# One pipeline for cross attention and FFN tiles, arena laid out for early weight loads, in a two-layer decoder

## The edit

1. `dense_steps` puts cross attention's and FFN's tiles into one staged pipeline, so that the FFN stages of a tile run some tiles behind its cross stages instead of behind the whole phase. For the last batch of layer 1 the FFN's first stage is five tiles behind, for the others nine.
2. `layer_norm_stats` takes a range of tiles: the FFN's statistics come in groups of four tiles, in groups of two in the last phase.
3. The arena is laid out anew: what a phase needs first (`A`, the ternary gate and up weights, the fp4 gate and up weights) lies where the phase before has done with its memory early. Those loads are steps of their own (`x_load`, `b_load`, `f_load`) that wait by `first_clear`, and the second weights (`VO`, down) have waits of their own. The fp4 gate and up weights are loaded once and kept, not once a batch.
4. The last batch's layer-1 cross attention has its memory in `operands`, the buffers of the attention's queries and keys, free when all attention is done, and its normalised tiles in `xn_a`. Its steps still follow the whole of the list.
5. A few modelled costs by which `merged` spaces the steps are different.

The diff, cut to its core (left out are the places where the new views, waits and names are only used):

```diff
             yield ("b_down", b, t), 1265
-    yield ("b_begin", b), START_COST
-    yield from staged(NT, ((0, 0), (2, 2), (3, 2), (4, 3), (1, 1), (5, 3)), pieces)
-
-
-def ffn1_steps(b):
+    return pieces
+
+
+def ffn1_pieces(b):
     nk = -(-FF1 // P)
 
     def pieces(t, stage):
@@ -373,7 +378,7 @@
             yield ("f_norm", b, t), 0
         elif stage == 1:
             for i in range(4):
-                yield ("f_round", b, t, i), 150
+                yield ("f_round", b, t, i), 229
         elif stage == 2:
             yield ("f_T", b, t), 200
         elif stage in (3, 4):
@@ -384,24 +389,52 @@
         elif stage == 5:
             for i in range(4):
                 yield ("f_hround", b, t, i), 310
+            if t == NT - 1 and b + 2 < BATCH:
+                yield ("x_load", 1, b + 1), 0
         elif stage == 6:
             for k0 in range(0, nk, TPB):
                 yield ("f_hT", b, t, k0), 180
         else:
             for k in range(0, nk, 2):
                 yield ("f_down", b, t, k), 430 * min(2, nk - k)
-    yield ("f_begin", b), START_COST
-    yield from staged(NT, ((0, 0), (6, 4), (3, 2), (5, 3), (7, 4), (1, 0), (4, 2), (2, 1)), pieces)
+    return pieces
+
+
+def dense_steps(l, b):
+
+    last = is_last(l, b)
+    cross, ffn = cross_pieces(l, b), (ffn1_pieces if l else ffn0_pieces)(b)
+    group = 2 if last else 4
+
+    def pieces(t, stage):
+        if stage < 10:
+            yield from cross(t, stage)
+        elif stage == 10:
+            if t % group == group - 1:
+                yield ("f_begin" if l else "b_begin", b, t + 1 - group, t + 1), 300
+            if t == NT - 1 and not last:
+                yield ("f_load_down" if l else "b_load_down", b), 0
+        elif stage == 20:
+            if t == NT - 1:
+                yield ("b_load", b), 0
+        else:
+            yield from ffn(t, stage - 11)
+    if (l, b) in ((0, 0), (0, 1), (0, 2), (1, BATCH - 1)):
+        yield ("x_load", l, b), 0
+    yield ("x_begin", l, b), START_COST
+    if (l, b) == (1, 0):
+        yield ("f_load", b), 0
+    if last:
+        yield from staged(NT, ((0, 0), (1, 1), (2, 2), (5, 3), (3, 2), (6, 3), (4, 2), (10, 3), (11, 5), (17, 9), (14, 7), (16, 8), (18, 9), (12, 5), (15, 7), (13, 6)), pieces)
+    elif l:
+        yield from staged(NT, ((0, 0), (1, 1), (2, 2), (5, 3), (3, 2), (6, 3), (4, 2), (10, 4), (11, 9), (17, 13), (14, 11), (16, 12), (18, 13), (12, 9), (15, 11), (13, 10)), pieces)
+    else:
+        yield from staged(NT, ((0, 0), (1, 1), (2, 2), (5, 3), (3, 2), (20, 2), (6, 3), (4, 2), (10, 3), (11, 9), (13, 11), (14, 11), (15, 12), (12, 10), (16, 12)), pieces)
 
 
 def chained(*parts):
     for p in parts:
         yield from p
-
-
-def after_attention_steps(l, b):
-    yield from cross_steps(l, b)
-    yield from (ffn1_steps(b) if l else ffn0_steps(b))
 
 
...
@@ -409,23 +442,25 @@
     last0 = FRONT1 + VALUES + (NG - 1) * EXPS + (NG - 2) * MAXIMA + OUT
     round1 = FRONT1 + VALUES + NG * POWERS
     opening = VALUES + EXPS + 2 * MAXIMA
-    cross0, cross1, weights0, weights1, weights_fp4, ffn0, ffn1 = 78000, 48000, 58000, 11250, 43800, 47000, 94000
+    cross0, cross1, weights0, weights1, weights_fp4, ffn0, ffn1 = 78000, 48000, 58000, 14962, 43800, 47000, 94000
     phases = [(chained(opening_steps(), first_layer_steps(0)), opening + round0,
                chained(fold_steps(0, 3), ternary_steps()), weights0 - 3 * FOLD)]
     for b in range(1, BATCH):
         phases.append((first_layer_steps(b), round0 if b < BATCH - 1 else last0,
-                       after_attention_steps(0, b - 1), cross0 + ffn0))
+                       dense_steps(0, b - 1), cross0 + ffn0))
     phases[1] = (*phases[1][:2], chained(phases[1][2], fold_steps(1)), phases[1][3] + weights1)
     phases[2] = (*phases[2][:2], chained(phases[2][2], fp4_weight_steps()), phases[2][3] + weights_fp4)
-    phases.append((second_layer_steps(0), round1, after_attention_steps(0, BATCH - 1), cross0 + ffn0))
+    phases.append((second_layer_steps(0), round1, dense_steps(0, BATCH - 1), cross0 + ffn0))
     for b in range(1, BATCH):
-        phases.append((second_layer_steps(b), round1 if b < BATCH - 1 else NG * POWERS,
-                       after_attention_steps(1, b - 1), cross1 + ffn1))
+        if b < BATCH - 1:
+            phases.append((second_layer_steps(b), round1, dense_steps(1, b - 1), cross1 + ffn1))
     order = [step for step, _ in merged((front_steps(0, 0), FRONT0, 0.0, 1.0), (fold_steps(0, 0, 3), 3 * FOLD, 0.0, 1.0))]
     order += [("load", 0), ("load", 1)] + [step for step, _ in fold_steps(0, 3, 3)]
     for attention, cost_a, other, cost_b in phases:
         order += [step for step, _ in merged((attention, cost_a, 0.0, 1.0), (other, cost_b, 0.0, 1.0))]
-    order += [step for step, _ in after_attention_steps(1, BATCH - 1)]
+    order += [step for step, _ in merged((second_layer_steps(BATCH - 1), NG * POWERS, 0.0, 1.0),
+                                         (dense_steps(1, BATCH - 2), cross1 + ffn1, 0.0, 1.0))]
+    order += [step for step, _ in dense_steps(1, BATCH - 1)]
     return [s for s in order if s[0] != "pause"]
...
@@ -605,29 +640,34 @@
                     names = " ".join(f"d{i}" for i in range(len(shape)))
                     view = view.rearrange(f"p ({names}) -> p {names}", **{f"d{i}": s for i, s in enumerate(shape[1:], 1)})
                 views.append(view)
-            assert at <= ARENA, at
+            assert at <= arena.shape[1], at
             return views
 
         fold_raw, fold_cT, fold_KB, fold_VB, fold_wk, fold_wv, fold_wq, fold_wo, fold_stA, fold_stV = carve(
             ([BATCH, DC], F32), ([2, BATCH * M], F32), ([2, BATCH, 2, M], F32), ([2, 2, BATCH * M], F32),
             ([2, 2, P], F32), ([2, 2, P], F32), ([2, C], F32), ([2, C], F32), ([4, 4 * M], F32), ([4, 2, C], F32))
-        cross_mem = []
-        for l in range(2):
+        def cross_carved(l, arena):
             rows = XHEADS[l] * M
-            cross_mem.append(carve(([CC, rows], F32), ([-(-rows // P), C], F32), ([2, CC, P], F32), ([C], F32),
-                                   ([2, rows], F32), ([-(-rows // P), P], F32), ([2, XHEADS[l]], F32),
-                                   ([2, XHEADS[l]], F32)))
+            A, xT, VO, *others = carve(
+                ([CC, rows], F32), ([2, CC, P], F32), ([-(-rows // P), C], F32), ([C], F32), ([2, rows], F32),
+                ([-(-rows // P), P], F32), ([2, XHEADS[l]], F32), ([2, XHEADS[l]], F32), arena=arena)
+            return A, VO, xT, *others
+
+        freed = operands[:, :, :].rearrange("p a n -> p (a n)").bitcast(F32)
+        cross_mem = {(l, b): cross_carved(l, freed if is_last(l, b) else arena) for l in range(2) for b in range(BATCH)}
         TERN = FF0 * C // P
         tern_raw, tern_tmp, tern_bf, tern_s = carve(([3, TERN], F32), ([TERN], F32), ([TERN], BF16), ([8], F32))
-        b_xqf, b_xq, b_xT, b_sig, b_hid, b_gu, b_dn, b_hq, b_hT, b_sc = carve(
-            ([C], F32), ([2, C], BF16), ([2, CC, P], BF16), ([FF0], F32), ([2, FF0], F32), ([2, CC, FF0], BF16),
-            ([FF0 // P, C], BF16), ([2, FF0], BF16), ([FF0 // P, P], BF16), ([4, 8], F32))
+        b_gu, b_xq, b_xT, b_xqf, b_sig, b_hid, b_dn, b_hq, b_hT = carve(
+            ([2, CC, FF0], BF16), ([2, C], BF16), ([2, CC, P], BF16), ([C], F32), ([FF0], F32), ([2, FF0], F32),
+            ([FF0 // P, C], BF16), ([2, FF0], BF16), ([FF0 // P, P], BF16))
+        b_sc = sb("b_sc", [P, 4, 8])
         w4_raw, w4_q, w4_t1, w4_t2, w4_amax, w4_T = carve(
             ([2, FF1], F32), ([2, FF1], F32), ([2, FF1], F32), ([FF1], F32), ([2, 2, FF1 // BLK], F32), ([2, HALF], F32))
         NK1 = -(-FF1 // P)
-        f_gu, f_dn, f_xq, f_xT, f_xt2, f_hid, f_t2, f_sig, f_hT, f_amax, f_amax_h = carve(
-            ([CC, 2 * FF1], F32), ([NK1, C], F32), ([2, C], F32), ([2, CC, P], F32), ([C], F32), ([2, FF1], F32),
-            ([FF1], F32), ([FF1], F32), ([NK1, P], F32), ([2, C // BLK], F32), ([2, 2, FF1 // BLK], F32))
+        f_t2, f_sig, f_hid, f_dn, f_hT, _, f_gu, f_xq, f_xT, f_xt2, f_amax, f_amax_h = carve(
+            ([FF1], F32), ([FF1], F32), ([2, FF1], F32), ([NK1, C], F32), ([NK1, P], F32), ([64], F32),
+            ([CC, 2 * FF1], F32), ([2, C], F32), ([2, CC, P], F32), ([C], F32), ([2, C // BLK], F32),
+            ([2, 2, FF1 // BLK], F32))
 
         qk_dram = [[scratch(f"qk_dram{l}_{b}", (2, NG, 3, HG * D, T), BF16) for b in range(BATCH)] for l in range(2)]
...
+        PHASES += [(k, 1, b) for b in range(BATCH - 1) for k in ("cross", "ffn")]
+        PHASES += [("cross", 1, BATCH - 1), ("ffn", 1, BATCH - 1)]
         PHASE_OF = {p: i for i, p in enumerate(PHASES)}
-        loads_before = np.cumsum([0] + [{"cross": 64, "ffn": 32 if p[1:2] == (0,) else 48}.get(p[0], 0) if len(p) > 1 else 0
-                                        for p in PHASES])
-
-        def phase_w(*phase):
-            return int(loads_before[PHASE_OF[phase] + 1])
```

(171 more changed lines are left out.)

51 lines of the change are left out of this document (27 added, 24 removed).

## The program it belongs to

```python
def forward(x, ctx):                 # x (4, 1024, 256), ctx (4, 77, 192), float32
    # layer 0
    x = x + causal_alibi_softmax_attention(layernorm(x))      # 16 heads of 16
    x = x + cross_attention(layernorm(x), ctx)                # 16 heads of 64, 77 keys, + bo
    x = x + bitlinear_ffn(layernorm(x))                       # ternary weights, 8-bit rows, 1024 wide
    # layer 1
    x = x + gated_power_attention(layernorm(x))               # 16 heads of 16, degree 2
    x = x + cross_attention(layernorm(x), ctx)                # 8 heads of 64, 77 keys, + bo
    x = x + fp4_ffn(layernorm(x))                             # blocks of 16, 704 wide
    return x
# cross attention: softmax(q k^T / 8) v Wo + bo
# bitlinear_ffn:   bitlinear(silu(bitlinear(x, gate)) * bitlinear(x, up), down)
# fp4_ffn:         fp4(silu(fp4(x) fp4(gate)^T) * (fp4(x) fp4(up)^T)) fp4(down)^T
```

## Baseline

| | before |
|---|---|
| median of 3 runs | 2854.99 us |
| the profiled execution's own time | 2863.15 us |
| its span in the profile | 2861.9 us |
| TensorE (PE) busy | 2335.0 us (82%) |
| VectorE (DVE) busy | 1935.4 us (68%) |
| ScalarE (ACT) busy | 1397.9 us (49%) |
| GpSimd (POOL) busy | 699.8 us (24%) |
| mean DMA rate | 54 GB/s |

### Its profile

One profiled execution on the slowest core, in us unless ns is written; L12 is line 12 of the kernel. 1 busy time (PEld: TensorE's weight loads), 2 busy tenths in 40 slices (PEclk: granted clock), 3 DMA queues, 4 the chain that ended last, 5 costly groups with the idle time before them and its releaser, 6 DMA issues. The chain is left out here.

```text
span 2861.9 us, 41776 instructions
## 1 busy us (share of the span) xinstructions
PE 2335.0 (82%) x15518; PEld 1374.5 (48%) x15518; DVE 1935.4 (68%) x4866; ACT 1397.9 (49%) x2697; POOL 699.8 (24%) x896
## 2 busy tenths in 40 slices
PE   7797779978799676887888878887998698979767
PEld 4343445534455343444445544544655355645545
DVE  2755677697376878566856678667765685677667
ACT  4355344444434433343554657645764475656411
POOL 0010012000121002210023322344443354444323
PEclk9898899989899887898889979988989799989989
DMA  6545312111411123211212211121122222120000
GB/s 178 117 109 124 84 36 58 26 47 43 119 31 39 47 44 82 61 36 39 39 38 46 48 46 44 25 70 31 32 51 45 61 51 51 25 55 9 28 31 15
DMA packets 95368, 154.65 MB, mean 54 GB/s; under 512 B 12062, under 2 KB 79782, under 8 KB 88542
## 3 DMA queue, kind: packets, MB, share of 16 engines
q1 hardware_dynamic: 87358, 120.85, 19.0%
q0 software_dynamic: 7808, 31.13, 3.5%
HBM read 102.92 MB, written 49.02 MB: 53 GB/s over the span
## 5 line engine op out<-in xcount | busy, mean ns | idle before, releaser
L1788 ACT ACTIVATE prob<-bank 128x512 f32<-128x512 f32 x576 | 324.7, 601 | 352.2 <-PE bank L900 179.2
L1826 ACT ACTIVATE prob<-prob 128x512 f32<-128x512 f32 x576 | 340.9, 630 | 104.0 <-DVE prob L1396 102.5
L1342 DVE CUSTOM_DVE_ANT_0 bank<-bank,mask_qk 128x128 f32<-128x128 f32 (+3 forms) x512 | 244.1, 505 | 87.4 <-PE bank L880 86.8
L880 PE MATMUL bank<-SK,SQ 102*128 102x512 bf16 (+3 forms) x768 | 217.4, 355 | 82.3 <-DVE row_max L1342 15.2
L1089 PE MATMUL bank<-arena 128*128 128x385 f32 (+2 forms) x640 | 247.0, 512 | 35.2 <-DMA arena<-VO_dram 34.1
L2038 POOL TENSOR_TENSOR prob<-prob,Y 128x256 f32<-128x256 f32 (+1 forms) x320 | 204.2, 649 | 261.0 <-ACT prob L1826 257.6
L1117 PE MATMUL bank<-arena 128*128 128x256 f32 (+1 forms) x960 | 262.5, 400 | 4.0 <-ACT arena L1914 3.9
L897 PE MATMUL bank<-SQ,SK 105*128 105x512 bf16 (+3 forms) x768 | 231.6, 350 | 31.0 <-DVE row_max L1342 9.3
L819 PE MATMUL bank<-ident,arena 128*128 128x128 f32 (+4 forms) x772 | 133.7, 301 | 127.4 <-POOL arena L2082 45.2
L1396 DVE TENSOR_SCALAR prob<-bank 128x512 int32<-128x512 int32 x288 | 192.2, 681 | 49.7 <-PE bank L967 49.2
L1723 ACT ACTIVATE arena<-bank 128x256 f32<-128x256 f32 (+5 forms) x260 | 131.6, 511 | 172.2 <-PE bank L819 54.6
(11 more groups left out here) (206 smaller groups left out, 4566.9 us busy)
## 6 DMA issues: line engine op xcount, KB each, us to landing
qk_dram<-qk_parts SPq DMA_DIRECT2D x128, 192.0 KB, 2.8
SQ<-qk_dram SPq DMA_DIRECT2D x32, 384.0 KB
SK<-qk_dram SPq DMA_DIRECT2D x32, 384.0 KB
SQ<-qk_dram SPq DMA_DIRECT2D x32, 256.0 KB
SK<-qk_dram SPq DMA_DIRECT2D x32, 256.0 KB
A_dram<-arena SPq DMA_DIRECT2D x48, 154.0 KB
VO_dram<-arena SPq DMA_DIRECT2D x48, 154.0 KB
arena<-fp_gu_dram POOLq DMA_DIRECT2D x4, 1408.0 KB, 6.5
```

The source lines that it names most:

```text
L880: e.matmul(bank[:, 0:width], SQ[s][0:MAX_ROW, h, t * P:(t + 1) * P], SK[s][0:MAX_ROW, h, k0:k0 + width], start=True, stop=True).then_inc(r ...
L1342: masked = e.tensor_tensor_reduce(bank[:, 0:width], bank[:, 0:width], mask_qk[:, HALF - width:HALF], 1.0, NEG, ALU.add, ALU.max, to)
L1788: e.activation(prob[number % NPROB][:, :], bank[:, :], ACT.Exp).then_inc(scalar_emptied, 1)
L1826: e.activation(pr, pr, ACT.Square, bias=EPS_POW / 2, scale=0.5).then_inc(squared, 1)
```

## A guess before measuring

TensorE standing still at phase boundaries was taken to cost time beside attention; in the tail neither TensorE nor VectorE was full. 2855 - 28 (tail) - 30 (idle beside attention) = 2797 us, between 2755 and 2835.

## On the chip

Faster: a run takes 1.6% less time than it did.

| | before | after |
|---|---|---|
| median | 2856.02 us (4 runs, 2853.34 to 2859.46) | 2806.68 us (4 runs, 2804.48 to 2817.95) |
| ratio to before, 95% interval | | 0.9841 [0.9819, 0.9864] |
| span of the profiled execution | 2861.9 us | 2816.7 us |
| granted clock over the span | 0.901 | 0.916 |

The kernel is 49 us (1.6%) faster, against 58 forecast. The execution that was profiled was the slowest of the four after, 11 us over their median.

What follows compares the result with a forecast made beforehand.

Steps and rivals of the forecast that it cites:

- the waits for VO: Beside attention: TensorE's 34.1 us of waits for VO in 4 cases, most of which the change should remove.
- Half of the rounding product's 45.2 us goes: TensorE's 45.2 us of waits for the rounding product on GpSimd, placed beside attention; perhaps half removed.
- 50 us of idle time removed and 30 kept: Beside attention: 50 us of TensorE's idle time removed, 30 of it kept as gain; VectorE's and GpSimd's work doesn't shrink.
- a fuller TensorE may be granted less clock: Beside attention: a reason to keep only 30 of 50 us; the clock may fall below the 0.90 shown.
- The tail: Last cross attention and FFN after all attention: 178.5 us before, 148 after; a gain of 30, of which 28 counted.
- shared steps: Tail steps of both cross attention and FFN: five tiles' cross work, some 20 us of VectorE's time, adds 19 us.
- hand-over: Tail, between cross attention and FFN: estimated at 12 us with statistics and load, gone after the change.
- little slack: Tail's shared steps: room for VectorE's added cross work; VectorE was busy 53.84 of 60 us in FFN steps.
- The strongest way to the other side: All seven overlapped phases: longer chains make TensorE wait on GpSimd, 10 us more in each, giving 2897 us; slower 0.06.

Runs made afterwards that it cites:

- serial kernel with late loads: Against the changed kernel, FFN's first stage eleven tiles behind cross attention in every phase and each phase's first weights loaded late: 2851.41 us, 0.9992 of before.
- serial tail: Against the changed kernel, FFN's first stage put back from five to eleven tiles behind in the last phase alone: 2820.89 us, 0.9886 of before.
- serial kernel: Against the changed kernel, FFN's first stage eleven tiles behind cross attention in every phase, early loads kept: 2855.62 us, 1.0010 of before.

## Afterwards

### Why the prediction was right on the total, and where its parts were off

**The outcome and its main cause.** The change took 49 us off (ratio 0.9841 [0.9819, 0.9864]), where 58 were forecast: about 12 us in the tail after all attention (179.3 to 167.3 us in the profiles) and some 35 us beside attention. The gain beside attention takes both halves of the change. The FFN's first tiles are normalised, rounded and transposed while the last cross tiles still feed TensorE, and the FFN's weights are there by then. With the overlap taken back and the early loads kept the kernel took 2855.6 us (1.0010 of before); with the loads late and the overlap kept 2834.5 us (0.9932); with both taken back 2851.4 us (0.9992). Counted beside a kernel with only the tail's overlap taken back (2820.9 us, 0.9886), the missing overlap costs 35 us and both missing cost 31; late loads alone cost 28. The prices don't add up because the two waits run side by side: once each is put back, the load and the chain of the first tile both start near the last cross tile's output, and they end within a few microseconds of each other.

Most of it lies in layer 1, where TensorE gets to the FFN sooner. From the end of cross attention's last output product to the FFN's first gate product it took 17.2, 17.2 and 16.0 us at the three starts before, partly filled with attention's products, and 5.2, 4.4 and 2.6 us after. With late loads alone it is 15.8, 15.8 and 12.0 us, with the overlap taken back about 10.8 at each, whether the loads are early or late. From the end of the first of these cross attentions to the last attention product it took 786.6 us before and 762.5 us after (762.6 and 762.2 in the profiles of the two kernels that differ from it only in the tail), 24 us of the gain. There is one profile of the kernel before, 7 us over its median, so this figure may be some us too large. In layer 0 no such hole was closed. Over 24 us around each of its four FFN starts TensorE is idle 42.5 us after and 36.0 before, and over layer 1's three 11.4 after and 22.9 before. How the rest of the gain is spread over layer 0 isn't settled.

**"Early loads and kept fp4 weights remove the waits for VO."** They are gone: 34.1 us of TensorE's waits became none. But this is not where the time came from. In the serial kernel with late loads the separate wait for `VO` already makes the starts of cross attention as good as in the changed kernel (57.1 us idle over seven stretches of 34 us, against 53.4 in the changed kernel and 77.2 before), and it takes as long as the kernel before. A wait that disappears from the list is no gain until the stretch behind it ends sooner. Where those 20 us went in that kernel isn't fully settled: 11 us reappear as idle time at its FFN starts, 2 us in its tail, and the rest is spread.

**"Half of the rounding product's 45.2 us goes; 50 us of idle time removed and 30 kept, since a fuller TensorE may be granted less clock."** The sum of 30 was close to the 35 measured, but partly by luck. The waits for `VO` that filled most of the 50 weren't what paid, the rounding product's waits did not fall beside attention at all, and the last reason was wrong. The 45.2 us had been read as waits beside attention, but 27.6 of them, with the longest of 12.6, lay in the tail, at the start of its FFN; beside attention they were 17.7 us before and 19.5 after, in the tail 12.7 after. The granted clock rose. Up to the last attention product TensorE's busy time fell from 2208.1 to 2194.3 us in a profile that has all its products, with 28 us less idle time, so a third of what was gained there is shorter busy time. The clock over the kernel went from between 0.897 and 0.904 in the runs before to between 0.916 and 0.921 after, and over 50 us from the seven FFN starts it went from 0.82 to 0.89 on average. A hole at a boundary is paid twice here, as idle time and as slow products behind it (the two levels are 1.2 and 2.4 GHz, so 0.72 in a stretch means that over half of it ran at the lower one). In the changed kernel four gate products take 2.67 us right behind such a hole and 1.45 us a little later:

```profile
2491.41 2.67 PE L1249 MATMUL bank<-arena 128*128 128x352 f32 x4 [1.70 <-ACT arena L1811]
2500.51 1.45 PE L1249 MATMUL bank<-arena 128*128 128x352 f32 x4
```

A higher mean clock isn't time gained by itself: the kernels with the overlap taken back were granted 0.907 to 0.913 and took as long as the kernel before with its 0.90.

The Trainium skill says in "TensorE: Matmul & The Clock Gate", Part 1, that "the default state is throttled, and activity releases the throttle". The traces agree at this start: the stretch with 7.7 of 24 us idle was granted 0.72, the same stretch with 3.2 us idle 0.93. The amount of idle time alone doesn't set it, as a stretch of the changed kernel with 12.5 of 24 us idle was granted 0.79.

**"The tail: 31 us of cross attention alone, 98 us of FFN, 19 us for the shared steps, 148 in all, so 30 us saved, of which 28 count."** The direction was right, the size over twice too large: 12 us. From the start of the statistics to the end of the span, as the forecast counts it, the tail went from 178.5 to 165.7 us, and all three terms were short. Cross attention alone lasts 35.9 us to the FFN's first normalisation, not 31. From that normalisation to the end the FFN alone had taken 105.0 us before, not 98: 12 us were taken off as a hand-over, and only 4.8 us (2752.09 to 2756.92) lay between the last cross step and that normalisation. Sharing stretches it by 24.8 us, not 19. The step that failed in the reasoning is the premise under all this, a tail "in which neither TensorE nor VectorE is full" and shared steps that go "into little slack". VectorE had next to none. It was read as 53.84 busy of 60 us, but 90% is what it shows when it runs back to back: in the shared 54 us it is busy 46.95 (87%), with 4.3 us of waits, and in the steps behind them 52.04 of 58 (90%), with 2.8. Sixteen extra VectorE instructions of 0.68 us put into the tail made it 10.6 us longer, nearly their full 10.9. So overlap there hides only what cross attention's own steps leave of VectorE (41.12 busy of 69 us before). Against a serial tail with the same loads and the same statistics the overlap gives 15 us; against the tail before it gives 12. The statistics in small groups probably cost the difference, which no run shows alone: VectorE is busy 129.6 us in the tail with 324 instructions, 125.7 before with 288.

**The strongest way to the other side,** longer chains in every queue that make TensorE wait on GpSimd more, didn't come: beside attention its waits for the rounding product were 17.7 us before and 19.5 after, where the forecast had put 10 us more in each of seven phases. What it named is real in one form. Giving attention's steps the room at the FFN's start, in the serial kernel, cut the idle time there from 70.2 to 53.0 us and still didn't make the kernel faster (2863.6 us, 5 to 8 us slower). Behind it the FFN's products then wait 20.8 us for the gate's products on VectorE, as none do in the serial kernel without that room; whether they are the whole reason is open. Such room together with the overlap was not tried.

### What to carry to other kernels

When a load and a dependency chain start from the same event, take away both or neither: each hides the other, and an experiment on one alone will say that it is worth nothing (or that it is worth everything, depending on which is still there). Before counting on slack in an engine, find out what "full" looks like in its rows: VectorE at 87 to 90% with hardly any waits had next to none. Compare busy times of two profiles only where both have recorded the same number of products. Pipelines of two phases are worth overlapping where the first one leaves the bounding engine free, and the worth is that free time, not the length of the overlapped steps.

### What the hardware did that was not expected

- The clock followed the holes: granted 0.60 over 34 us with 19.7 us idle before, 0.80 with 10.8 us idle after; over the whole kernel 0.90 became 0.92. Up to the last attention product shorter busy time gave 13.8 us, half as much as the idle time's 28.2. But kernels at 0.91 were no faster than the one at 0.90.
- The same list of steps up to the last attention product took 2646.0, 2632.5 and 2636.8 us in three profiled executions (the changed kernel, and the two that differ from it only in the last phase), so a difference of 10 us between two single profiles in a span of 2600 us says little; the sums over stretches at the same boundary repeated within some 2 us (54.0, 53.9 and 51.8 us idle over the seven FFN starts).
